# Joint 80-column scatter matmuls for the last 64 pairs, seven matmuls for the last memory, another order

## The edit

For subs 2 and 3 a pair takes 3 matmuls instead of 6: both rows' tokens (114 partitions) go in at once, against `weighted_wide` with 80 columns, 40 for each row. `iota_wide` is made so that a row's one-hot falls in its own 40 columns and the other 40 are zero; VectorE therefore builds 80 columns for each of these pairs, in `minor_wide` and in `weighted_wide`. Subs 2 and 3 are cut into 6 units each (6, 6, 6, 6, 4, 4 pairs), so there are 18 units; PSUM's four output banks become one ring. ScalarE makes the first part of the split probability in place of VectorE. The last memory of subs 1 to 3 is projected by one matmul each, from a copy with every column group repeated four times, after the first matmul of the first projection; sub 0 keeps its four. The `lead` load moves from ScalarE's queue to the head of SyncE's, and one warming matmul is dropped. The orders on TensorE, VectorE and ScalarE are rewritten. The diff, with the semaphores' declarations and the host's unpacking left out:

```diff
-SIZES = (11, 11, 10) * (SUBS - 1) + (11, 11, 6, 4)
+
+JOINT_SUBS = 2
+SPLIT_UNITS = 3 * (SUBS - JOINT_SUBS)
+SIZES = (11, 11, 10) * (SUBS - JOINT_SUBS) + (6, 6, 6, 6, 4, 4) * JOINT_SUBS
 UNITS = len(SIZES)
 EDGES = tuple(sum(SIZES[:i]) for i in range(UNITS + 1))
-OUT_BUFS = 2
-BY_DVE = 2
+JOINT_AT = SUB * (SUBS - JOINT_SUBS)
+
+FILLS = SPLIT_UNITS + UNITS
+OUT_BANKS = 4
+BY_DVE = (FILLS - 3, FILLS - 1)
...
-SPLIT_STEPS = 4
+SPLIT_STEPS = 3
...
-WARM = 5
+WARM = 4
...
+def fill_of(i):
+    return 2 * i if i < SPLIT_UNITS else SPLIT_UNITS + i
...
-def dve_evictions(i):
-
-    return max(0, i - (UNITS - BY_DVE))
+def dve_evictions(e):
+
+    return sum(at < e for at in BY_DVE)
+
+
+def act_evictions(e):
+    return e - dve_evictions(e)
...
+        last4 = sb("last4", [P, SUBS, STRIPS, SUB])
...
+        iota_wide = sb("iota_wide", [P, WIDTH], BF16)
         item = sb("item", [P, PAIRS], I32)
...
         major_hot = sb("major_hot", [P, PAIRS, P], BF16)
-        minor_hot = sb("minor_hot", [P, PAIRS, MINORS], BF16)
-        weighted = sb("weighted", [P, PAIRS, PARTS, MINORS], BF16)
+        minor_hot = sb("minor_hot", [P, JOINT_AT, MINORS], BF16)
+        weighted = sb("weighted", [P, JOINT_AT, PARTS, MINORS], BF16)
+        minor_wide = sb("minor_wide", [P, SUB * JOINT_SUBS, WIDTH], BF16)
+        weighted_wide = sb("weighted_wide", [P, SUB * JOINT_SUBS, PARTS, WIDTH], BF16)
         out_sb = sb("out_sb", [P, PAIRS * WIDTH])
...
-        out_ps = [[bank(f"out_ps{b}_{r}") for r in range(2)] for b in range(OUT_BUFS)]
+        out_ps = [bank(f"out_ps{b}") for b in range(OUT_BANKS)]
...
+        def out_cols(i, r):
+
+            n = MINORS * SIZES[i] if i < SPLIT_UNITS else WIDTH * SIZES[i]
+            return slice(WIDTH * EDGES[i] + n * r, WIDTH * EDGES[i] + n * (r + 1))
+
+        def out_bank(e, n):
+            return out_ps[e % OUT_BANKS][:, 0:n]
...
+            sp.dma_start(lead[:, :], lead_dram).then_inc(lead_loaded, 16)
             for n in range(len(X_PIECES)):
                 load_x(n)
             for i in range(UNITS):
-                cols = out_cols(i, 0, 2)
-                sp.wait_ge(out_by_act, act_evictions(i + 1))
-                if dve_evictions(i + 1):
-                    sp.wait_ge(out_by_dve, dve_evictions(i + 1))
+                cols = unit_cols(i)
+                sp.wait_ge(out_by_act, act_evictions(fill_of(i + 1)))
+                if dve_evictions(fill_of(i + 1)):
+                    sp.wait_ge(out_by_dve, dve_evictions(fill_of(i + 1)))
                 sp.dma_start(out_dram[:, cols], out_sb[:, cols]).then_inc(stored, 16)
...
             pool.wait_ge(pool_step, IOTA_AT)
+            for r in range(2):
+                pool.iota(iota_wide[HALF * r:HALF * (r + 1), :], pattern=[[1, WIDTH]], base=-MINORS * r,
+                          channel_multiplier=0, allow_small_or_imprecise_dtypes=True).then_inc(pool_step, 1)
+            pool.wait_ge(pool_step, WIDE_AT)
             pool.memset(prob[:, :, :, SEQ:HALF], 0.0).then_inc(pool_step, 1)

         @block.scalar
         def _(act):
-            act.dma_start(lead[:, :], lead_dram).then_inc(lead_loaded, 16)
             act.dma_start(item[:, :], item_dram).then_inc(item_loaded, 16)
...
+            def first_part(u):
+                act.wait_ge(pt_full, u + 1)
+                act.activation(parts2[:, SUB * u:SUB * (u + 1), 0, :], p_ps.unsqueeze(2).to_broadcast((P, SUB, 2)),
+                               ACT.Copy).then_inc(first_part_ready, 1)
+
             def evacuate(i):
                 act.wait_ge(out_full, i + 1)
-                for r in range(1 if i >= UNITS - BY_DVE else 2):
-                    act.activation(out_sb[:, out_cols(i, r, r + 1)], out_ps[i % OUT_BUFS][r][:, 0:MINORS * SIZES[i]],
-                                   ACT.Copy).then_inc(out_by_act, 1)
+                for r in range(2 if i < SPLIT_UNITS else 1):
+                    cols = out_cols(i, r)
+                    act.activation(out_sb[:, cols], out_bank(fill_of(i) + r, cols.stop - cols.start), ACT.Copy)\
+                        .then_inc(out_by_act, 1)
...
+            act.wait_ge(lead_loaded, 16)
+            act.activation(last4[:, 1:SUBS, :, :], last[:, SUB:].rearrange("p (u g) -> p u g", g=SUB).unsqueeze(2)
+                           .to_broadcast((P, SUBS - 1, STRIPS, SUB)), ACT.Copy).then_inc(last4_ready, 1)
...
@@ -269,27 +305,36 @@
             exponentials(0)
             tanh(1, 2)
             tanh(1, 3)
+            first_part(0)
             tanh(2, 0)
             copy_scores(1)
+            evacuate(0)
             tanh(2, 1)
             exponentials(1)
-            evacuate(0)
+            evacuate(1)
             tanh(2, 2)
+            first_part(1)
+            evacuate(2)
             tanh(2, 3)
-            evacuate(1)
             tanh(3, 0)
             copy_scores(2)
+            evacuate(3)
             tanh(3, 1)
             exponentials(2)
-            evacuate(2)
+            evacuate(4)
             tanh(3, 2)
+            first_part(2)
             tanh(3, 3)
-            evacuate(3)
+            evacuate(5)
             copy_scores(3)
-            evacuate(4)
+            evacuate(6)
             exponentials(3)
-            for i in range(5, UNITS):
-                evacuate(i)
+            evacuate(7)
+            first_part(3)
+            evacuate(8)
+            for i in range(9, UNITS):
+                if fill_of(i) not in BY_DVE:
+                    evacuate(i)
...
-            def hot(n, chunk, codes, to, width):
-                pairs, shape = slice(chunk * n, chunk * (n + 1)), (P, chunk, width // 2, 2)
-                numbers = iota[:, 0:width].rearrange("k (m a) -> k m a", a=2).unsqueeze(1).to_broadcast(shape)
-                return dve.tensor_tensor(to[:, pairs, :].rearrange("k g (m a) -> k g m a", a=2), numbers,
-                                         codes[:, pairs, :].unsqueeze(2).to_broadcast(shape), ALU.is_equal)
+            def hot(chunk, at, codes, numbers, to):
+                shape = (P, chunk, to.shape[-1] // 2, 2)
+                numbers = numbers.rearrange("k (m a) -> k m a", a=2).unsqueeze(1).to_broadcast(shape)
+                return dve.tensor_tensor(to.rearrange("k g (m a) -> k g m a", a=2), numbers,
+                                         codes[:, at:at + chunk, :].unsqueeze(2).to_broadcast(shape), ALU.is_equal)

             def majors(u, n):
-                hot(MAJOR_CHUNKS * u + n, MAJOR_CHUNK, major2, major_hot, P).then_inc(major_ready, 1)
+                at = SUB * u + MAJOR_CHUNK * n
+                hot(MAJOR_CHUNK, at, major2, iota[:, :], major_hot[:, at:at + MAJOR_CHUNK, :]).then_inc(major_ready, 1)

             def minors(u, n):
-                hot(MINOR_CHUNKS * u + n, MINOR_CHUNK, minor2, minor_hot, MINORS).then_inc(minor_ready, 1)
+                at = SUB * u + MINOR_CHUNK * n
+                hot(MINOR_CHUNK, at, minor2, iota[:, 0:MINORS], minor_hot[:, at:at + MINOR_CHUNK, :])\
+                    .then_inc(minor_ready, 1)
+
+            def minors_wide(n):
+
+                if n == 0:
+                    dve.wait_ge(pool_step, WIDE_AT)
+                at = MINOR_CHUNK * n
+                hot(MINOR_CHUNK, JOINT_AT + at, minor2, iota_wide[:, :], minor_wide[:, at:at + MINOR_CHUNK, :])\
+                    .then_inc(minor_ready, 1)
...
-            def split_prob(u):
+            def other_parts(u):
                 pairs = slice(SUB * u, SUB * (u + 1))
                 left = prob_rest[:, pairs]

                 def twice_sub(ap):
                     return ap.unsqueeze(2).to_broadcast((P, SUB, 2))

-                dve.wait_ge(pt_full, u + 1)
-                dve.tensor_copy(parts2[:, pairs, 0, :], twice_sub(p_ps)).then_inc(part_step, 1)
+                dve.wait_ge(first_part_ready, u + 1)
+                dve.tensor_tensor(left, p_ps, parts2[:, pairs, 0, 0], ALU.subtract).then_inc(part_step, 1)
                 dve.wait_ge(part_step, SPLIT_STEPS * u + 1)
-                dve.tensor_tensor(left, p_ps, parts2[:, pairs, 0, 0], ALU.subtract).then_inc(part_step, 1)
+                dve.tensor_copy(parts2[:, pairs, 1, :], twice_sub(left)).then_inc(part_step, 1)
                 dve.wait_ge(part_step, SPLIT_STEPS * u + 2)
-                dve.tensor_copy(parts2[:, pairs, 1, :], twice_sub(left)).then_inc(part_step, 1)
-                dve.wait_ge(part_step, SPLIT_STEPS * u + 3)
                 dve.tensor_tensor(parts2[:, pairs, 2, :], twice_sub(left), parts2[:, pairs, 1, :], ALU.subtract)\
                     .then_inc(part_step, 1)
...
-                shape = (P, g1 - g0, PARTS, MINORS // 2, 2)
-                plain = minor_hot[:, g0:g1, :].rearrange("k g (m a) -> k g m a", a=2).unsqueeze(2).to_broadcast(shape)
+                if i < SPLIT_UNITS:
+                    hots, to, width = minor_hot[:, g0:g1, :], weighted[:, g0:g1, :, :], MINORS
+                else:
+                    pairs = slice(g0 - JOINT_AT, g1 - JOINT_AT)
```

(163 more changed lines are left out.)

## The program it belongs to

```python
# all_memory (2048, 50, 64), last_memory (2048, 64), seq_item (2048, 50), 5000 items, f32
a = einsum('bsh,kh->bsk', all_memory, Ur)
l = einsum('bh,kh->bk', last_memory, Wr)
h = tanh(a + l[:, None, :])
probs = softmax(einsum('bsh,h->bs', h, Vr_w) + Vr_b, axis=-1)
out = zeros((2048, 5000)).at[arange(2048)[:, None], seq_item].add(probs)
```

## The kernel as it stood

| | |
|---|---|
| time, median of 3 (lowest to highest) | 53.93 us (53.88 to 54.28) |
| the profiled execution's own time | 53.9 us |
| its span, slowest core (of 8: 50.2 to 52.1 us) | 52.1 us |
| busy: TensorE / VectorE / ScalarE | 40.2 / 32.5 / 25.2 us |
| matmuls recorded, of them scatter (L521) | 982, 768 |
| scatter matmuls, busy | 13.4 us |
| granted TensorE clock, core 5 | 1.00 until 37 us, 0.50 from 38 us on |
| DMA | 8.96 MB, mean 172 GB/s |
| of it on the instruction queue q8 | 7 packets, 0.11 MB |

### One profiled run, no edit

The page is one execution under the profiler, slowest core; times in us unless marked ns, Lnnn a source line. Parts: engine busy times, 40 slices in busy tenths (PEclk is TensorE's granted clock), DMA queues, the critical chain, the costliest instruction groups (busy, mean ns, idle before and its releaser), DMA issues.

```text
span 52.1 us, 2224 instructions; the slowest of 8 cores (50.2 to 52.1 us)
## 1 busy us (share of the span) xinstructions
PE 40.2 (77%) x982; PEld 26.9 (52%) x982; DVE 32.5 (62%) x81; ACT 25.2 (48%) x63; POOL 0.9 (2%) x7
## 2 busy tenths in 40 slices
PE   2959997949999999999999999992950881594200
PEld 2819542425364456749538658872940880583100
DVE  0302489999049897738999829999499990003200
ACT  0362325333367453975935975583930580384200
POOL 2400000000000000000000000000000000000000
PEclk9999999999999999999999999999955555555555
DMA  0599999999830000017080034277272628608880
GB/s 0 113 310 179 249 243 268 296 326 300 305 153 14 13 0 0 0 37 303 25 330 16 13 152 162 65 284 303 72 287 101 270 88 321 264 15 330 343 314 20
DMA packets 3609, 8.96 MB, mean 172 GB/s; under 512 B 528, under 2 KB 1296, under 8 KB 3600
## 3 DMA queue, kind: packets, MB, share of 16 engines
q1 hardware_dynamic: 3168, 8.52, 47.7%
q10 hardware_dynamic: 432, 0.31, 2.0%
HBM read 3.59 MB, written 5.24 MB: 169 GB/s over the span
## 4 chain that ended last, share of the span: by engine, by line
PE 57%; DMA 18%; issue 12%; ACT 4%; SPq 2%; DVE 1%
PE out_ps L521 22%; PE a_ps L458 19%; DMA x<-x_dram 18%; PE s_ps L480 7%; PE misc_ps L496 4%; PE a_ps L465 4%; ACT out_sb L253 4%; SPq L190 2%; PE misc_ps L504 1%; DVE out_sb L443 1%
## 5 line engine op out<-in xcount | busy, mean ns | idle before, releaser
L521 PE MATMUL out_ps<-weighted,major_hot 50*128 50x40 bf16 x768 | 13.4, 185 | 6.3 <-issue 5.8
L521 PEld LDWEIGHTS out_ps<-weighted,major_hot 50*128 50x128 bf16 x768 | 12.0, 98 | 7.6 <-issue 7.1
L458 PE MATMUL a_ps<-x,lead 128*128 128x416 f32 (+1 forms) x32 | 15.1, 555 | 1.0 <-DMA x<-x_dram 1.0
L253 ACT ACTIVATE out_sb<-out_ps 128x440 f32<-128x440 f32 (+3 forms) x24 | 11.0, 510 | 9.4 <-PE out_ps L521 9.3
L229 ACT ACTIVATE h<-a_ps 128x416 f32<-128x416 f32 (+1 forms) x16 | 8.1, 505 | 8.0 <-PE a_ps L465 7.8
L318 DVE TENSOR_TENSOR major_hot<-iota,major 128x1024 bf16<-128x1024 bf16 x16 | 10.7, 681 | 0.0
L364 DVE TENSOR_TENSOR weighted<-minor_hot,parts 128x1320 bf16<-128x1320 bf16 (+3 forms) x13 | 9.7, 768 | 0.0
L458 PEld LDWEIGHTS a_ps<-x,lead 128*128 128x128 f32 x32 | 5.2, 196 | 4.8 <-DMA x<-x_dram 2.2
L465 PE MATMUL a_ps<-eye,l_parts 128*128 128x416 bf16 (+1 forms) x16 | 5.3, 333 | 0.0
L443 DVE COPY out_sb<-out_ps 128x240 f32<-128x240 f32 (+1 forms) x2 | 0.7, 366 | 5.8 <-PE out_ps L521 5.8
L480 PE MATMUL s_ps<-h,rest 128*32 128x160 f32 x80 | 4.0, 304 | 0.0
(11 more groups left out here) (34 smaller groups left out, 18.4 us busy)
## 6 DMA issues: line engine op xcount, KB each, us to landing
out<-out_sb SPq DMA_DIRECT2D x8, 440.0 KB, 3.5
x<-x_dram SPq DMA_DIRECT2D x4, 384.0 KB, 10.2
x<-x_dram SPq DMA_DIRECT2D x3, 416.0 KB, 10.6
out<-out_sb SPq DMA_DIRECT2D x3, 400.0 KB, 3.4
x<-x_dram SPq DMA_DIRECT2D x2, 208.0 KB, 3.8
out<-out_sb SPq DMA_DIRECT2D x1, 240.0 KB, 3.2
lead<-lead_dram ACTq DMA_DIRECT2D x1, 192.0 KB, 3.1
out<-out_sb SPq DMA_DIRECT2D x1, 160.0 KB, 2.2
```

The lines of the kernel that those rows point to most:

```text
L253: act.activation(out_sb[:, out_cols(i, r, r + 1)], out_ps[i % OUT_BUFS][r][:, 0:MINORS * SIZES[i]], ACT.Copy).then_inc(out_by_act, 1)
L458: pe.matmul(to, u_t, x[:, u, cols], start=True, stop=False)
L521: ins = pe.matmul(out_ps[i % OUT_BUFS][r][:, cols], major_hot[tokens, g, :], weighted[tokens, g, c, :], start=c == 0, stop=c == PARTS - 1)
```

## Forecast, written ahead of the run

It took VectorE, feeding the scatters, and TensorE, with issue stops and half clock, to bound the kernel from the last scores on. Last scatter near 47.6 us, plus 2.9 tail, plus 1.8 from span to time: 52.3 us (50.6 to 54.5).

## Timing with the edit

Run time went up by 2.3%.

The changed kernel takes 55.12 us, the median of 4 runs (54.94 to 55.43), against 53.91 us before in the same runs: ratio 1.023, 95% interval 1.018 to 1.029. It is slower. The profiled execution took 55.03 us, 53.2 us of it the span of the slowest core (core 6; all eight 51.5 to 53.2 us).

What follows compares the result with a forecast made beforehand.

Steps and rivals of the forecast that it cites:

- the last scatter: On TensorE: the end of the last scatter, expected near 47.6 us; it was 49.1 us before.
- TensorE's issue stops: In TensorE's scatters: stops of up to 2.11 us, taken for waits on instructions, would nearly go with 192 joint matmuls, not 384.
- the price of a joint matmul: On TensorE: each joint matmul streams 80 columns, about 35 ns at full clock, some 70 ns at half.
- the clock: On TensorE: expected to fall to half in the idle stretch of some 3.5 us and rise again in the unbroken run.
- the last probabilities: Ahead of the last 138 joint matmuls on TensorE: expected at about 39.6 us, after some 3.5 us of idle.
- how much of the added work idle time would take: On VectorE: of 5.2 us added, about 2.6 us fill idle time before the splits; last weighing ends about 45.6 us.
- the tail behind the last scatter: At the kernel's end: eviction and store after the last scatter, taken as 2.9 us, as before the change.
- The prediction's case at full clock: On TensorE: 138 joint matmuls keep up with VectorE and end at 46.1 us, giving a time of 50.9 us.
- The named way to be slower: On TensorE: clock at half to the end, one instruction wait, about 55.0 us; chance of slower by over 1%: 0.20.

## Looking back

### Why the prediction was wrong

It said 52.3 us (50.6 to 54.5), faster; the kernel took 55.12 us, 2.3% slower (ratio 1.018 to 1.029).

**The main cause.** The joint matmuls, which take both rows of a pair at once, double the columns that VectorE builds for the last 64 pairs. Its busy time rises from 32.5 to 37.9 us on the slowest cores, and its last weighing ends 3.7 us later (median of the cores, 42.5 to 46.2 us). That uses up what TensorE gains. With VectorE building only 40 of the 80 columns and TensorE still streaming 80, the ratio to before was 0.973 instead of 1.023. With the joint matmuls and their smaller units undone and the new order kept, the kernel was as fast as before. What turned an even balance into a loss lies in the tail: while a 16 KB packet of TensorE's instructions is fetched, the issue of a store can be held until it ends, and the last packet, which had ended 2.0 to 2.2 us ahead of the end of the last eviction, now ends between 1.6 us ahead of it and 0.3 us behind it on seven of the eight cores. With twelve tiny matmuls added at the start, which moved this packet 0.9 to 2.1 us earlier on seven cores and the last scatter 0.3 us earlier, the ratio fell from 1.023 (1.018 to 1.029) to 1.011 (1.005 to 1.016), about half of the loss. These ratios are each to the kernel before as it ran beside them.

**The sum, in medians over the cores.** Last weighing: 3.70 us later. From it to the last scatter: 2.27 us instead of 6.24, a gain of 3.97. From there to the end of the last eviction: 0.17 us longer, with one eviction of 320 columns where the two last had 160 each. From there to the end of the span: 3.76 instead of 2.42 us, a loss of 1.34. Together 1.24 us slower; the median span went from 51.51 to 52.75 us.

**Right: what TensorE's issue stops are, and that they go.** The prediction took the stops, up to 2.11 us with no wait shown, for waits on instructions. In the trace before, core 5, packets of the instruction queue end at 34.61, 39.26, 43.24 and 47.33 us, and TensorE goes on at 36.10, 40.54, 44.82 and 48.80 us, 1.3 to 1.6 us behind each. So it goes on every 4.0 to 4.4 us, for about 128 matmuls with their weight loads. Its chain of waits has the stops (start us, us), beside the one of 2.11 us that starts at 38.43:

```profile
35.07 1.04 issue
...
43.17 1.66 issue
...
47.84 0.96 issue
```

In the kernel after no such stop is left behind the last transposition; with the joint matmuls undone they are back, up to 2.75 us on the slowest core. The Trainium skill's page "Runtime: NRT & Kernel Launch", section "Instruction fetch mechanics", says that instructions are refilled in 16 KiB blocks of 256. The packets of 16,384 bytes and the stops after about 128 pairs of weight load and matmul agree. It also calls the cost "mostly hidden"; before the change the four stops on core 5 were 5.8 us (1.04, 2.11, 1.66 and 0.96) of the 6.2 us that TensorE stood idle behind 34 us, so here the measurement decides against that.

**Right: the price of a joint matmul and the clock.** I had 35 ns at full and 70 ns at half clock from the cost of 416 columns. On core 6 they start every 35.8 ns at a granted clock of 1.00 and about every 66 ns at 0.50. The clock did fall behind the idle gap of 2.5 us and did come back: on core 6 at 44.4 us, on core 7 at 46.6, on core 1 at 48.2.

**Met in part by luck: the last scatter.** It was forecast at 47.6 us and ended at 47.7 us on the slowest core, 48.5 us in the median. The steps to it were off in both directions: the last probabilities came at 40.9 us there instead of 39.6, and the joint matmuls behind them took 6.6 us instead of the 8 us that the forecast amounts to. The half clock cost little here: with TensorE's idle gap filled by two large matmuls and the clock at 1.00, the last scatter followed the last weighing 1.6 us sooner, and the end of the span only 0.4 us sooner, as the stores were held then too.

**Wrong: how much of the added work idle time would take.** The step was that 5.2 us are added to VectorE, of which about 2.6 us fill idle time. The 5.2 us were right (5.4 measured); but the last weighing moved by 3.7 us, so only about 1.7 us found idle time. Between 10 and 20 us, ahead of all wide work, VectorE stood idle for 1.9 us before and 2.1 us after (medians over the cores); between 20 and 42 us it was 3.2 us before and 1.2 us after. Only the second stretch gave room. The miss is 1.1 us.

**Wrong: the tail behind the last scatter.** This is the term that the number missed by. The prediction carried 2.9 us over from the profile before. It measured 5.4 us on the slowest core (47.7 to 53.2), and 4.3 us instead of 2.8 in the median. The sum saw the instruction packets only as a cost to TensorE, and never asked what the last one does to the stores. It started at 44.6 to 46.5 us, not much later than before (44.7 to 46.1), but it took 1.3 to 2.7 us instead of 0.9 to 1.8, among stores that now follow each other more closely, and the issue of a store that met it took up to 2.11 us instead of 0.33. The sum also took no account of 18 stores in one queue instead of 13: behind a hold of 2 us three or four of them are waiting, and they are issued every 0.5 us. How much of the tail is the hold and how much the number of stores is not separated. This miss is 2.5 us on the slowest core, and it alone would have put the forecast at 54.8 us. (The prediction's case at full clock adds up to 50.8 us, not 50.9, which changes nothing.)

**The named way to be slower was not the one.** It was the clock staying at half to the end together with an instruction wait on TensorE, for 55.0 us. The size is near, the reason isn't: no issue stop came, and on the slowest core the clock was back at full 3.3 us before the last scatter ended. The chance of 0.20 for slower was too low mostly because the tail was taken as fixed.

What stays open: why a packet of 16 KB takes 0.9 us at some places in the kernel and 1.3 to 2.7 us among the last stores, and what exactly it blocks in the issue of a store. Not tried were a kernel with VectorE's width halved and the last packet out of the way, and joint matmuls with fewer, larger stores.

### What to carry to other kernels

A transformation that makes one engine's instructions fewer by making another's tiles wider has to be priced on the chain of the second: here 192 fewer matmuls were paid with 5.4 us of VectorE, and the path moved to it. Idle time counts as room only if the added work can be ordered into it. Where a trace shows instruction packets, mark when each runs: a change of TensorE's instruction count moves them, and with one that ran among the last stores the last store was issued up to 1.7 us late here, though no engine's row shows it.

### What the runs showed of the hardware that was not expected

- A packet of TensorE's instructions and the issue of a store disturb each other. A store's issue took 0.33 us; while such a packet ran it took up to 2.11 us in the kernel after and 2.82 us with VectorE's width halved, and ended 0.37 or 0.38 us behind the packet's end on all seven cores of the kernel after where one was held at all. Before the change it happens too: on core 5 the issue at 38.26 us took 1.36 us, with a packet ending at 39.26 us, far from the end of the kernel.
- Before the change one 16 KB packet, for about 128 matmuls with their weight loads, came about every 4.3 us in the scatter. 128 short matmuls of 14 ns (66 of 40 columns in 0.94 us) take 1.8 us and stood waiting; 128 joint ones of 36 ns take 4.6 us and ran without a stop.
- A GpSimd clear of 7680 bf16 elements on each of 128 partitions (6.50 us) ran while a VectorE cast, which takes 0.22 us without it, took 3.61 us on core 4 and 3.4 to 4.2 us on all eight. The clear ended at 8.84 us on each core and the cast at 8.9 to 9.0 us, so the cast stood still until the clear was done.
